# Next image's position convolution and first norm among this image's attention windows, its projections beside the second norm

### What does this kernel compute?

```python
x = x + dwconv3x3(x, pos_w, pos_b)              # position convolution
y = layernorm(x) * ln1_g + ln1_b                # over the 128 channels of a pixel
q, k, v = split(y @ qkv_w + qkv_b)
qw, kw = window_means(q), window_means(k)       # 49 windows of 8 x 8 pixels
idx = top_k(qw * SCALE @ kw.T, 4)               # four windows for each window
att = softmax(q_window * SCALE @ k[idx].T)      # 4 heads, 64 queries, 256 keys
o = att @ v[idx] + dwconv5x5(v, lepe_w, lepe_b)
x = x + o @ wo_w + wo_b
z = layernorm(x) * ln2_g + ln2_b
x = x + gelu(z @ mlp_w1 + mlp_b1) @ mlp_w2 + mlp_b2
```

### Which lines change?

The work of an image's head is spread over the image before it. In each row of windows, TensorE also makes one chunk of the next image's position convolution, mean and variance; VectorE makes its four taps, residual, deviation, norm and window sums; ScalarE makes the square, logarithm and exponential. In the tail, each chunk of the second norm is followed by the three projections of a chunk of the next image, with three copies by ScalarE and one by VectorE. The first 5 x 5 taps of the next image's first row stand before the last product of the MLP. The banks freed for this come from the scores, which now have one buffer of two banks, so the scores of a window wait for the exponentials of the window just before. The new residual stream has a buffer of its own and is moved by GpSimd after the second norm. The padded image is loaded directly, where ScalarE had copied it into its padding. The first image's head stands alone ahead of the loop; the last image has no next one.

```diff
-        p_scores = ps("scores", [C, 2, 2, 512])
+        p_scores = ps("scores", [C, 2, 512])
             def scores(n, i, odd, v):
                 pe.wait_ge(S["sel"], at(n + 1))
-                pe.wait_ge(S["exp"], at(n - 1))
+                pe.wait_ge(S["exp"], at(n))
...
+            def projections(b, c):
+                pe.wait_ge(S["y"], at(NCK * b + c + 1))
...
+                pe.wait_ge(S["kcopy"], at(NCK * b + c))
+                pe.wait_ge(S["vcopy"], at(NCK * b + c))
+                pe.wait_ge(S["vpad"], at(NCK * b + c))
+                pe.wait_ge(S["qc"], at(NCK * b + c))
+                pe.sem_inc(S["issue_pe"], 1)
+                for t, k in ((1, 4), (2, 5), (0, 6)):
+                    last = pe.matmul(bank[k][:, 0:CPX], wqkv[:, t * C:(t + 1) * C], y[:, NWIN * c:NWIN * (c + 1), :], start=True, stop=True)
+                last.then_inc(S["kv"], 1)
...
   # TensorE, at the end of a window v of row r
+                        if more:
+                            if v == 0:
+                                conv(b + 1, r, range(DVE_TAPS3, 7))
+                            if v == 1:
+                                conv(b + 1, r, range(7, 9))
+                            if v == 3:
+                                mean(b + 1, r)
+                            if v == 6:
+                                var(b + 1, r, odd)
...
   # TensorE, the tail
                 for c in range(NCK + 2):
                     if c < NCK:
                         out_proj(b, c)
                     if 1 <= c <= NCK:
                         mean2(b, c - 1)
                     if c >= 2:
                         var2(b, c - 2)
+                    if more and c == 0:
+                        choose_means(b + 1)
+                    if more and c == 1:
+                        choose_logits(b + 1)
+                    if more and c < NCK:
+                        projections(b + 1, c)
                 for c in range(NCK + 1):
                     if c < NCK:
-                        mlp_in(b, c)
+                        mlp_in(b, c, more)
+                    if c == NCK and more:
+                        first_lepe(b + 1)
                     if c >= 1:
                         mlp_out(b, c - 1)
...
   # VectorE, at the end of a window v of row r
+                        if more:
+                            if v == 0:
+                                position(b + 1, r, 0)
+                                position(b + 1, r, 1)
+                            if v == 1:
+                                position(b + 1, r, 2)
+                                position(b + 1, r, 3)
+                            if v == 2:
+                                residual(b + 1, r)
+                            if v == 3 and not first:
+                                norm(b + 1, r - 1, 1 - odd)
+                            if v == 4:
+                                deviation(b + 1, r, odd)
+                            if v == 5 and not first:
+                                window_sums(b + 1, r - 1)
...
   # VectorE, the tail
+                for c in range(NCK + 4):
                     if c < NCK:
                         residual2(b, c)
+                    if 1 <= c <= NCK:
                         deviation2(b, c - 1)
...
+                    if more and 1 <= c <= NCK:
+                        image_values(b + 1, c - 1)
                     if c >= 4:
                         norm2(b, c - 4)
...
   # ScalarE, among the windows and in the tail
+                        if more:
+                            if v == 1 and not first:
+                                log_var(b + 1, r - 1, 1 - odd)
+                                deviate(b + 1, r - 1, 1 - odd)
+                            if v == 5:
+                                square(b + 1, r, odd)
...
+                for c in range(1, NCK + 3):
                     if c <= NCK:
                         square2(b, c - 1)
+                    if 2 <= c <= NCK + 1:
                         log_var2(b, c - 2)
                     if c >= 3:
                         deviate2(b, c - 3)
+                    if more and c <= NCK:
+                        copy_kv(b + 1, c - 1)
+                        queries(b + 1, c - 1)
```

More of the change, by code:

```diff
@@ L850, in share, with chunk @@
             return total * v // NWIN
-        def std1(c):
-            return kv[:].rearrange("c w t p -> c (w t p)")[:, 2 * CPX * c:2 * CPX * c + CPX]
         def std2(c):
             return x1[:, ck(c)]
[L858 to L862, removed]
+        def chunk(a, c):
+            return a[:, bass.ds(c * CPX, CPX)]
         def ck(c):
@@ L874, in load, with choice, store @@
             def load(b):
-                sp.dma_start(flat[:], x_d[bass.ds(b, 1)].rearrange("o c n -> (o c) n")).then_inc(S["load"], 16)
-            load(0)
+                sp.dma_start(padded[:].rearrange("c h w -> c (h w)"), x_d[bass.ds(b, 1)].rearrange("o c n -> (o c) n")).then_inc(S["load"], 16)
+            def choice(b):
+                sp.wait_ge(S["topidx"], at(b + 1))
+                sp.wait_ge(S["sel"], at(NW * b))
+                sp.dma_start(chosen[:].rearrange("o (w k) -> o w k", k=TOPK), top_at[:, 0:TOPK]).then_inc(S["chosen"], 16)
+            def store(b):
+                sp.wait_ge(S["fin"], at(NCK * (b + 1)))
+                sp.dma_start(out_img[bass.ds(b, 1)].rearrange("o c n -> (o c) n"), z[:]).then_inc(S["stored"], 16)
             def serve(b, more):
                 if more:
[L881 to L891, removed]
+                    sp.wait_ge(S["x1"], at(NCK * (b + 2)))
+                    load(b + 2)
+                choice(b + 1)
+                store(b)
+            load(0)
+            sp.wait_ge(S["x1"], at(NCK))
+            load(1)
+            choice(0)
+            if B > 2:
+                with sp.Fori(0, B - 2) as b:
+                    serve(b, True)
+            serve(B - 2, False)
+            store(B - 1)
             sp.wait_ge(S["stored"], 16 * B + START)
@@ L896, in _, with windows @@
             pool.memset(vpad[:], 0.0).then_inc(S["zero"], 1)
-            pool.memset(padded[:], 0.0).then_inc(S["zero"], 1)
             pool.memset(eps[:], LN_EPS).then_inc(S["zero"], 1)
-            pool.sem_inc(S["sel"], START)
-            pool.sem_inc(S["stored"], START)
-            with pool.Fori(0, B) as b:
+            for n in ("sel", "stored", "moved"):
+                pool.sem_inc(S[n], START)
+            for c in range(NCK):
+                pool.wait_ge(S["x1"], at(c + 1))
+                pool.sem_inc(S["issue"], 1)
+                pool.tensor_copy(x1[:, ck(c)], x1n[:, ck(c)]).then_inc(S["moved"], 1)
+            def windows(b):
                 pool.wait_ge(S["chosen"], 16 * b + 16)
+                pool.wait_ge(S["kcopy"], at(NCK * (b + 1)))
                 pool.wait_ge(S["vcopy"], at(NCK * (b + 1)))
@@ L917, in _ @@
                 each_row(pool, row)
+            with pool.Fori(0, B - 1) as b:
+                windows(b)
+                for c in range(NCK):
+                    pool.wait_ge(S["z"], at(NCK * b + c + 1))
+                    pool.wait_ge(S["x1"], at(NCK * (b + 1) + c + 1))
+                    pool.sem_inc(S["issue"], 1)
+                    pool.tensor_copy(x1[:, ck(c)], x1n[:, ck(c)]).then_inc(S["moved"], 1)
+            windows(B - 1)
         @block.tensor
@@ L924, in _, with conv @@
             pe.wait_ge(S["const"], 144)
[L926 to L932, removed]
+            def conv(b, c, taps):
+                if taps[0] == DVE_TAPS3:
+                    pe.wait_ge(S["load"], 16 * b + 16)
+                    pe.wait_ge(S["x1"], at(NCK * b + c))
+                    pe.wait_ge(S["fin"], at(NCK * (b - 1)))
+                    pe.sem_inc(S["issue_pe"], 1)
+                for k in taps:
+                    last = pe.matmul(bank[2][:, 0:CPX], diag3[:, k, :], padded[:, bass.ds(c * WIN + k // 3, WIN), k % 3:k % 3 + W],
+                                     start=(k == DVE_TAPS3), stop=(k == 8))
+                if taps[-1] == 8:
+                    last.then_inc(S["conv"], 1)
@@ L934, in mean @@
             def mean(b, c):
                 pe.wait_ge(S["x1"], at(NCK * b + c + 1))
[L936 to L940, removed]
+                pe.wait_ge(S["log"], at(NCK * b + c))
+                pe.sem_inc(S["issue_pe"], 1)
+                pe.matmul(bank[3][:, 0:CPX], mean_of[:], chunk(x1n, c), start=True, stop=True).then_inc(S["mean"], 1)
@@ L941, in var @@
+            def var(b, c, odd):
                 pe.wait_ge(S["sq"], at(NCK * b + c + 1))
[L942 to L946, removed]
+                pe.sem_inc(S["issue_pe"], 1)
+                pe.matmul(bank[3][:, 0:CPX], mean_of[:], sq[:, odd, :], start=True, stop=True).then_inc(S["var"], 1)
@@ L956, in choose @@
[L956 to L960, removed]
+                if c == 0:
+                    pe.wait_ge(S["vtc"], at(NW * b))
+                    pe.wait_ge(S["ptc"], at(NW * b))
```

(203 more changed lines are left out.)

127 lines of the change are left out of this document (73 added, 54 removed).

### What does the profiler show before the change?

The page is one execution under the profiler, slowest core; times in us unless marked ns, Lnnn a source line. Parts: engine busy times, 40 slices in busy tenths (PEclk is TensorE's granted clock), DMA queues, the critical chain, the costliest instruction groups (busy, mean ns, idle before and its releaser), DMA issues. The chain is left out here.

```text
span 10609.9 us, 190556 instructions
## 1 busy us (share of the span) xinstructions
PE 8157.2 (77%) x50816; PEld 4900.1 (46%) x50816; DVE 7523.5 (71%) x17479; ACT 4101.9 (39%) x9487; POOL 4809.6 (45%) x6769
## 2 busy tenths in 40 slices
PE   8888888888888888885577777777777777766783
PEld 4444444444444444442455555555555555554331
DVE  7776667777666677773677777777777777765664
ACT  4444444544444444542222333232323233222445
POOL 2222222222222222223777777777777777773000
PEclk9999999999999999997788888888888888877986
DMA  0000000000000000004777777777777777773205
GB/s 17 13 14 14 13 13 14 11 4 14 14 14 14 13 14 14 1 8 136 231 235 238 239 241 231 235 238 235 236 235 235 233 243 240 228 219 119 73 0 194
DMA packets 374890, 1254.48 MB, mean 118 GB/s; under 512 B 70424, under 2 KB 71960, under 8 KB 359448
## 3 DMA queue, kind: packets, MB, share of 16 engines
q0 software_dynamic: 285696, 950.77, 30.4%
q1 hardware_dynamic: 85640, 265.63, 6.6%
q10 hardware_dynamic: 2448, 25.69, 0.6%
HBM read 1055.68 MB, written 186.12 MB: 117 GB/s over the span
## 5 line engine op out<-in xcount | busy, mean ns | idle before, releaser
L272 POOL DMA_INDIRECT sa_got<-scratch_table,sa_idx x3600 | 3621.8, 1006 | 1198.8 <-issue 1022.0
L914 POOL COPY at_kvsel<-at_kv 128x128 f32 x3136 | 1162.8, 372 | 3580.9 <-issue 3237.0
L339 DVE SCALAR_TENSOR_TENSOR sa_got<-sa_got,sa_frac 128x256 f32<-128x256 f32 (+1 forms) x3600 | 1528.8, 479 | 956.5 <-DMA sa_got<-scratch_table,sa_idx 868.3
L510 PE MATMUL sa_p_turn<-sa_ident,sa_smp 128*128 128x128 f32 (+1 forms) x3600 | 730.7, 322 | 1117.9 <-DVE sa_smp L344 1109.9
L658 ACT ACTIVATE sa_samp<-sa_p_turn 128x384 f32<-128x384 f32 (+1 forms) x1200 | 580.7, 487 | 2070.1 <-PE sa_p_turn L510 2065.8
L1229 DVE SCALAR_TENSOR_TENSOR at_oimg<-at_vpad,at_taps,at_oimg (+1 forms) x1584 | 1090.8, 689 | 114.2 <-DVE at_oimg L1217 67.6
L510 PEld LDWEIGHTS sa_p_turn<-sa_ident,sa_smp 128*128 128x128 f32 (+1 forms) x3600 | 486.4, 166 | 1341.3 <-issue 1322.6
L344 DVE SCALAR_TENSOR_TENSOR sa_smp<-sa_got,sa_frac 128x128 f32<-128x128 f32 (+1 forms) x3600 | 1054.8, 348 | 42.6
L518 PE MATMUL sa_p_conv<-sa_samp,sa_wdcn 128*128 128x256 f32 x3744 | 981.0, 414 | 9.4 <-ACT sa_img L667 9.4
L1373 ACT ACTIVATE at_probT<-at_bank 128x512 f32<-128x512 f32 x784 | 468.2, 597 | 1073.6 <-PE at_bank L994 1073.6
L1016 PE MATMUL at_bank<-at_vpad,at_diag 128*128 (+1 forms) x2016 | 865.0, 543 | 0.0
(11 more groups left out here) (232 smaller groups left out, 13530.5 us busy)
## 6 DMA issues: line engine op xcount, KB each, us to landing
scratch_table<-sa_trow SPq DMA_DIRECT2D x416, 256.0 KB
sa_got<-scratch_table,sa_idx POOLq DMA_INDIRECT x3600, 3.8
at_flat<-in_x SPq DMA_DIRECT2D x16, 1568.0 KB, 10.1
scratch_after<-at_oimg SPq DMA_DIRECT2D x16, 1568.0 KB, 6.8
sa_shared<-scratch_after SPq DMA_DIRECT2D x16, 1568.0 KB, 9.8
sa_xin<-scratch_after SPq DMA_DIRECT2D x64, 392.0 KB, 6.0
scratch_after<-sa_img ACTq DMA_DIRECT2D x16, 1568.0 KB, 7.5
qu_xin<-scratch_after SPq DMA_DIRECT2D x16, 1568.0 KB, 6.5
```

Source lines behind the costliest of these rows:

```text
L272: pool.indirect_dma_start(out=got[rows, slot, k, :], out_offset=None, in_=tables[j][:, :], in_offset=bass.IndirectOffsetOnAxis(ap=idx[rows ...
L339: last = dve.scalar_tensor_tensor(out=got[rows, slot, k, 0:2 * C], in0=got[rows, slot, k, 2 * C:4 * C], scalar=frac[rows, j, 3 * g + k, t, ...
L510: last = pe.transpose(p_turn[(j + t + g) % 2][:, k * TP:k * TP + m], smp[0:m, g, k, :], ident[0:m, 0:m])
L914: copy = pool.tensor_copy(kvsel[:, buf(odd, v), :, k, :], kv[:, bass.ds(src, 1), :, :].rearrange("c o t p -> c (o t) p"))
```

### How long did it take before?

| | before |
|---|---|
| time, median of 3 (range) | 10608.41 us (10594.52 to 10612.95) |
| the profiled execution: own time, span | 10611.57 us, 10609.9 us |
| TensorE matmul busy | 8157.2 us (77%) |
| VectorE busy | 7523.5 us (71%) |
| ScalarE busy | 4101.9 us (39%) |
| GpSimd busy | 4809.6 us (45%) |
| mean granted TensorE clock | 0.882 of full |

### What was expected?

Chains closing once per window and chunk were taken to bound it: windows plus 52, tail plus 49, head minus 73, 420 us over 15 images; with one-time 40 and 20, 11,090, taken as 11,040 us, range 10,800 to 11,300.

### Faster or slower?

The edit cost 4.4% of the run time.

The changed kernel took 11,076.57 us, median of 4 runs (11,068.54 to 11,086.52), against 10,607.56 for the one before in the same comparison: a ratio of 1.0444, 95% interval 1.0426 to 1.0463. It is slower by 469 us, in the direction and close to the size that was forecast.

What follows compares the result with a forecast made beforehand.

Steps and rivals of the forecast that it cites:

- The tail's chain: Tail, second norm to next image's projections: each chunk is serial, from products to projections, about 8.3 us with handovers.
- 60 us for seven chunks: Tail: seven serial chunks of the second norm and next image's projections take 60 us instead of 21.
- The windows: Attention windows: added work and one score buffer lengthen them from about 170 to about 222 us an image, plus 52.
- the longer of two chains: Windows: VectorE's chain, about 3.3 us plus added work, or TensorE and ScalarE's, 3.9 us, 4.7 with convolution taps.
- 0.18 us after the scaled probabilities: Windows: when TensorE's transposes start, used in sizing the chain of TensorE and ScalarE.
- 73 us of head: Start of an image: some 73 us of head is removed from each of 15 images.
- The 9 taps: Tail, before the last MLP product: the next image's first taps add 7 us.
- The first head alone: Ahead of the loop, paid once: standing alone and unpipelined, it is some 40 us longer.
- the last windows: Last image, paid once: its windows take 20 us longer.
- its own sum of 11,090: Whole kernel: the terms add up to 11,090 us; 11,040 was taken since handovers may overlap.
- The other side: Whole kernel: neither chain closes, only 42 us of VectorE and 18 of projections return for 73 removed; 10,400 us; faster 0.10.

### Why was the prediction right?

**The main cause.** The change removes a stage that stood alone and puts its work into two stages whose chains close once per chunk and once per window. The larger loss is in the tail: for each chunk a projection waits for ScalarE's copies of the chunk before, the copies stand behind the square of the second norm, and the square waits for a mean that TensorE issues only after the projection before. From output projection to MLP that took 75 us where it had taken 20.5, in 15 images. With ScalarE's copies alone put ahead of its norm steps, the same work took 10,703 us instead of 11,077, against 10,607 before the change, and this stretch 47.5 us. The order, not the amount of work, cost 373 of the 469 us. Part of the 373 is TensorE's clock, which rose in this stretch from 0.78 to 0.93.

**The tail's chain, foreseen, but mis-sized.** The prediction added it up as 8.3 us for a chunk at the durations of the trace before; it took 10.36. Most of what is missing is TensorE's clock. Its products were priced at the durations they had when the engine was busy. In the new tail it stands idle 3.86 us in a chunk, the granted clock of the last four chunks is 0.83, so part of the time is at the lower of its two levels (1.2 instead of 2.4 GHz), and six projection matmuls take 3.60 us instead of 2.49. With products that nothing reads put into this wait in the last four chunks, their clock was 0.98 and a chunk took 8.61 us, close to the 8.3; one run of that took 10,972 us instead of 11,077. The 0.3 us that are left are handovers: the prediction names them, but its terms add up to 8.3 without them. Its 60 us for seven chunks are 58 by this sum, and for the stage before it says 19 us in one place and 21 in another, where 20.4 were measured. The Trainium skill, page "TensorE: Matmul & The Clock Gate", section "Part 1: The HAM clock gate", says that the throttled state is the default and activity releases it; the two clocks of these chunks, 0.83 with the wait and 0.98 with it filled, agree.

**The windows, foreseen, a little too long.** Forecast were 222 us, 52 more; they took 211, 42 more. One part is settled: the kernel before with a single score buffer and nothing else changed took 183 us for its windows instead of 169 and 10,824 us in all. Scores, the weighting of values and the transposes then all stand between one exponential and the next. The other 28 us come with the next image's work: in the changed kernel the last image, which has no next one, takes the same 183 us for its windows. The forecast took the longer of two chains window by window and came out 11 us too long, 31.7 us for a row of windows against 30.1. It read the transposes as starting 0.18 us after the scaled probabilities; that is how long TensorE had been idle, and the distance is 0.06 us before and some 0.5 with one score buffer. How the 28 us divide between the engines is open. With three of the four position taps left out, two windows of a row became 1.0 and 1.45 us shorter and the next 0.95 longer, but VectorE also stood about 10 us an image in waits for which the profile has no cause, and the time, 11,074 us, hardly moved. TensorE's clock in the windows, which fell from 0.99 to 0.96 (0.95 with the single buffer alone), may have a part in both shares; no run separates it. A second score buffer in the changed kernel was not tried, since its banks are in use. The Trainium skill, page "PSUM — Partial Sum Buffer", section "PSUM bank collisions raise a hardware error", says that another engine's access to a bank while TensorE writes it raises a hardware error when both are in the same 32 partitions, also at disjoint columns; no run here shows that.

**What was removed.** 73 us of head were forecast; from the MLP's end to the next first scores it had been 77, and nothing of it was left: the scores start as the last product ends. The 9 taps put before the last MLP product cost 6.8 us, as forecast (7).

**What is paid once.** The first head alone was put at 40 us, without a working, and the last windows at 20. They cost 71 and 13. In the first head TensorE takes up the convolution of a chunk only behind the variance of the chunk before, at 15.0, 25.0 and 38.2 us for the first three.

**What cancelled.** The total came within 37 us of the 11,040, closer than its terms, and that is partly luck. Over 15 images the windows were forecast 150 us too long, the tail 180 too short and the gain from the removed head 57 too small. The prediction also took 50 us off its own sum of 11,090 because handovers might overlap; in the tail they did not, they came on top.

**The other side.** The time of 10,400 us needed work to fill idle time without closing a chain. Even without the worst of the tail's chain, with ScalarE's copies put first, an image takes 300.3 us against 299.9 before, because 43 us of windows, 27 of tail and the removed 69 cancel. What is left of the loss there, 96 us, is mostly the first head, whose first scores came at 165.8 us instead of 91.9, and 14 us of the last windows.

### What carries over to other kernels?

Work moved beside other work is not free where an engine has to issue it behind something that depends on its own result of the round before. Write the order of each engine down for one round and follow the waits from a step back to itself: the sum of that loop, not the busy time of any engine, is the round. Where one exists, first move the independent copies ahead of the dependent steps, and price TensorE in the loop at its lower clock if the loop leaves it idle.

### What did the hardware show that was not expected?

Four more products of 448 columns, which nothing reads, in each of four chunks of the tail made the changed kernel 105 us faster (one run), since TensorE's clock in these chunks rose from 0.83 to 0.98. Giving up one of two score buffers alone cost 217 us, 2.1%, in the kernel before, whose VectorE was busy for 142 of 160 us among the windows. And with three position taps left out, VectorE stood twice an image, 6.92 and 3.13 us, in waits whose cause stays open.
